# GpSimd's six wide products of a recurrence at other turns, and TensorE's rows of B ahead of the gate products

### What is the reference?

```python
def step(state, inp):
    dt_t, u_t, b_t, c_t, g_t = inp
    a = a_base[None] * (0.5 + g_t)[..., None]
    decay = jnp.exp(dt_t[..., None] * a)
    state = decay * state + dt_t[..., None] * b_t[:, None, :] * u_t[..., None]
    y_t = jnp.sum(state * c_t[:, None, :], axis=-1) + D_param * u_t
    return (state, y_t)
...
# then a router over 16 experts and a shared one: silu(x @ gate) * (x @ up), times the weight, @ down
```

### What does the change do?

GpSimd makes the wide product of turns 5, 14, 25, 34, 44 and 50 (before: 5, 47, 52, 56, 59 and 62), three or four turns ahead; the loads of their rows of B move with them. From turn 30 TensorE's row of B for the next VectorE turn is made at the end of the turn, after the sum and the side work and ahead of that turn's gate product; before, it was the first instruction of the turn that used it.

```diff
-POOL_DBU = {5: 2, 47: 43, 52: 48, 56: 53, 59: 56, 62: 59}
+POOL_DBU = {5: 2, 14: 11, 25: 22, 34: 31, 44: 40, 50: 46}
 BY_POOL = {ahead: q for q, ahead in POOL_DBU.items()}
-B_ROW_AT = {2: 47, 43: 52, 48: 56, 53: 59, 56: 62}
+B_ROW_AT = {2: 14, 11: 25, 22: 34, 31: 44, 40: 50}
 DVE_TURNS = [q for q in range(NQ) if q not in POOL_DBU]
...
-    return [p for p in DVE_TURNS if p > 1 and q == (p - 1 if p <= ONE_BANK else p)]
+    return [p for p in DVE_TURNS if p > 1 and p <= ONE_BANK and q == p - 1]
+
+
+def row_after(q):
+
+    return next((p for p in DVE_TURNS if p > q), None) if q >= ONE_BANK and q in DVE_TURNS else None
...
         if q < NQ:
             side_add("pe", q)
+            if row_after(q):
+                i_next, n_next = divmod(row_after(q), NS)
+                pe.append((f"b{n_next}", i_next))
...
                 side_work(q)
+                if row_after(q):
+                    if row_after(q) % NS == 0:
+                        pe.wait_ge(*upto("bc_lo", row_after(q) // NS))
+                    spread_b(row_after(q))
                 if q in EARLY_AT:
                     gate_product(EARLY_AT[q])
```

### What did one profiled run look like?

How to read it: one execution, slowest core, us unless ns; L and a number is a source line. 1 busy time by engine, 2 the same in 40 slices (tenths; PEclk the granted TensorE clock), 3 DMA queues, 4 the chain that set the end, 5 groups by cost and what they waited for, 6 DMA issues and landing times.

```text
span 620.4 us, 6656 instructions
## 1 busy us (share of the span) xinstructions
PE 551.6 (89%) x1860; PEld 312.9 (50%) x1860; DVE 518.3 (84%) x710; ACT 368.7 (59%) x644; POOL 410.6 (66%) x266
## 2 busy tenths in 40 slices
PE   6899998999989987988787679779998999899997
PEld 2443342576668533333322233334445588688885
DVE  0899997647879898999999999989897899577664
ACT  4843467876023499858656555656565567765553
POOL 2777883640050202699999989998988677575665
PEclk9899998998999989899999899889998999999999
DMA  7000004700220003232222232322222545334430
GB/s 268 0 1 1 2 0 160 322 0 2 69 69 1 1 0 98 89 101 83 71 76 77 93 91 97 110 97 86 89 93 75 197 145 166 108 120 125 124 110 17
DMA packets 24788, 53.29 MB, mean 86 GB/s; under 512 B 3057, under 2 KB 3345, under 8 KB 24241
## 3 DMA queue, kind: packets, MB, share of 16 engines
q1 hardware_dynamic: 24752, 52.88, 25.9%
HBM read 51.41 MB, written 1.46 MB: 85 GB/s over the span
## 4 chain that ended last, share of the span: by engine, by line
PE 53%; DVE 27%; POOL 6%; ACT 6%; issue 6%; DMA 1%; DVEq 0%; SPq 0%; POOLq 0%; ACTq 0%
PE ps L1257 22%; DVE arena L2232 10%; DVE arena L2205 5%; PE ps L1190 5%; POOL arena L2312 5%; PE ps L1044 2%; DVE arena L1916 2%; PE ps L1027 2%; PE ps L921 2%; PE ps L875 2%; PE ps L876 2%; PE ps L934 1%; PE ps L960 1%; PE ps L844 1%; PE ps L963 1%
## 5 line engine op out<-in xcount | busy, mean ns | idle before, releaser
L2312 POOL TENSOR_TENSOR arena<-arena 128x512 f32<-128x512 f32 (+1 forms) x120 | 218.1, 1842 | 35.6 <-DVE arena L2232 18.0
L2232 DVE TENSOR_TENSOR_SCAN arena<-ps,carry,arena 128x512 f32<-128x512 f32 x116 | 141.4, 1263 | 0.4 <-ACT ps L1722 0.4
L1722 ACT ACTIVATE ps<-arena,abase 128x512 f32<-128x512 f32 x128 | 88.1, 691 | 82.9 <-DVE arena L2232 82.7
L1190 PE MATMUL ps<-arena,core 128*128 128x512 f32 x256 | 126.2, 616 | 0.3 <-POOL arena L2312 0.2
L2479 POOL TENSOR_TENSOR h_lo<-arena,h_hi 128x512 fp32r<-128x512 f32 x68 | 88.6, 1304 | 45.6 <-ACT h_hi L1781 43.4
L1257 PE MATMUL ps<-x_parts,w_hi 128*128 128x512 f32 x208 | 83.2, 427 | 12.1 <-ACT arena L1765 6.8
L2205 DVE TENSOR_TENSOR arena<-ps,arena 128x1024 f32<-128x1024 f32 x58 | 69.7, 1203 | 8.7 <-PE ps L1297 8.6
L1190 PEld LDWEIGHTS ps<-arena,core 128*128 128x128 f32 x256 | 50.5, 198 | 37.5 <-issue 33.5
L2300 DVE TENSOR_TENSOR ps<-ps,arena 128x512 f32<-128x512 f32 x58 | 40.4, 697 | 29.3 <-PE ps L1257 24.7
L1257 PEld LDWEIGHTS ps<-x_parts,w_hi 128*128 128x128 f32 x208 | 39.4, 189 | 29.9 <-issue 10.7
L1781 ACT ACTIVATE h_hi<-arena 128x512 fp32r<-128x512 f32 x68 | 42.6, 626 | 15.4 <-DVE arena L2305 14.9
(11 more groups left out here) (290 smaller groups left out, 1127.8 us busy)
## 6 DMA issues: line engine op xcount, KB each, us to landing
arena<-c_rows SPq DMA_DIRECT2D x64, 256.0 KB, 3.1
arena<-weight_rows SPq DMA_DIRECT2D x64, 256.0 KB, 3.2
arena<-in_wB SPq DMA_DIRECT2D x2, 2048.0 KB, 12.4
arena<-in_wD SPq DMA_DIRECT2D x6, 384.0 KB, 4.0
b_row<-b_rows SPq DMA_DIRECT2D x6, 256.0 KB, 3.6
arena<-in_cstB SPq DMA_DIRECT2D x1, 1368.0 KB, 5.7
wC<-in_wC SPq DMA_DIRECT2D x1, 1056.0 KB, 17.3
x<-in_x SPq DMA_DIRECT2D x4, 256.0 KB, 4.9
```

The source lines that it names most:

```text
L1190: mm(bank(c + 2 * (i % 2)), CORE_("eye"), PRC[:, (2 * q + c) % PR_RING, :], start=False, stop=(n == NS - 1)).then_inc(*done(f"y{n}_{c}", i))
L1722: A(bank(6 + c), ch(DTG[:, c, :], i), ACT.Exp, scale=ABASE[:, c * NS + n:c * NS + n + 1]).then_inc(*done(f"dec{n}_{c}", i))
L2232: nc.vector.tensor_tensor_scan(ST[:, k % ST_RING, :], bank(6 + c), dbu_at(q)[:, c, :], CARRY[:, k:k + 1], ALU.mult, ALU.add).then_inc(*don ...
L2312: mul = lambda o, a, b: nc.gpsimd.tensor_tensor(o, a, b, ALU.mult)
```

### What were the times without the change?

| | us |
|---|---|
| median of 3 runs (lowest to highest) | 619.26 (617.64 to 624.27) |
| the profiled execution's own time | 622.43 |
| its span in the profile | 620.4 |
| busy in the span: TensorE, VectorE, ScalarE, GpSimd | 551.6, 518.3, 368.7, 410.6 |

### What was expected?

In the second recurrence VectorE was taken to set the pace up to 400 us, TensorE to bound 400 to 475 us. Sum: 619.3 - 3.6 - 4.1 + 1.0 = 612.6 us, range 606.5 to 619.0.

### Did it help?

Run time went up by 0.56%.

| | before | after |
|---|---|---|
| median (lowest to highest), us | 618.69 (617.64 to 624.27), 8 runs | 622.86 (619.36 to 623.81), 8 runs |
| profiled execution, us | 622.43 | 623.66 |
| its span, us | 620.4 | 621.7 |
| TensorE, VectorE, ScalarE, GpSimd busy, us | 551.6, 518.3, 368.7, 410.6 | 555.0, 517.7, 368.7, 409.0 |

The ratio is 1.0056, with a 95% interval of 1.0036 to 1.0077: a small loss, clear of noise. The two profiles show only 1.3 us of it, because the profiled execution of before was one of its slower ones (622.43 us against a median of 618.69). So the traces are read here for where time goes inside the recurrence, and the sizes are taken from the timed ratios.

A forecast was written before the change was run, and what follows sets the result against it.

The forecast's parts named there:

- The row one gate product earlier gives 4.1 us: From 400 us, earlier rows remove most of VectorE's 8.6 us waits; half of TensorE's 8.3 us idle counted, 4.1 us.
- Three products fewer on VectorE before turn 44 give 3.6 us: Up to turn 43, where VectorE is full, GpSimd also takes 14, 25 and 34: 3 x 1.203 = 3.6 us saved.
- GpSimd's 7.1 us are taken up by a lag of up to four turns, for about 1 us: GpSimd's 3 x 2.36 us extra before turn 44 is absorbed, as VectorE may run four turns ahead; cost about 1 us.
- VectorE gets products back where it idles: VectorE takes three products back among the last turns, where it idles 3 us per 25; no term in the sum.
- The strongest rival of the forecast, 622.8 us: GpSimd falls four turns behind, VectorE and TensorE wait; 7.1 us paid, 3.6 saved, no idle recovered: 622.8 us; no own chance.

### Why was the prediction wrong?

The forecast was 612.6 us, faster by over 1% as the likeliest; measured was 622.86 us against 618.69, slower by 0.56%. The main cause is that GpSimd had no room before turn 51 (before the change it was busy 24.55 of 25 us in 300 to 325 us and all of 375 to 400). It took five wide products of 2.36 us, those of turns 14, 25, 34, 44 and 50, fell up to 7.6 us behind VectorE (3.2 before), and TensorE's sums waited 12.4 us for it (0.2 before); VectorE then waited for TensorE's rows of B. With the rows of B placed as in the change, but only the product of turn 5 left to GpSimd, the kernel was 4.6 us faster than the changed one (ratios 0.9981 and 1.0056), though VectorE then has 6 us more to do.

- **The row one gate product earlier gives 4.1 us.** Right. With the rows alone moved the kernel took 616.12 us, 4.2 us less than before (0.9933, 0.9903 to 0.9964), and VectorE's waits for rows fell from 8.6 to 0.8 us. The 4.1 us were half of TensorE's idle time, and the half was a guess; that it met the 4.2 us so closely is luck.
- **Three products fewer on VectorE before turn 44 give 3.6 us.** The VectorE time was saved, the gain not kept. Turns 0 to 37 took 128.21 us for 130.75, 2.5 less; turns 37 to 51 took 1.9 more than before, and 5.6 more than with the rows alone moved. With 14, 25 and 34 added to GpSimd's old turns, and nothing given back, the gain of 2.5 us by turn 37 was followed by a loss of 3.9 in turns 37 to 51, and the kernel took 618.06 us against 616.12 with the rows alone: no gain, probably a small loss.
- **GpSimd's 7.1 us are taken up by a lag of up to four turns, for about 1 us.** This step failed. The three early products beside the old ones cost 1.9 us where the sum had them at -3.6 + 1.0, so the lag cost about 5.5 us, not 1 (an estimate from two ratios whose intervals overlap). Four turns is what the ring of states allows, some 14 us, and VectorE's scans indeed never waited on it. The slack is shorter where other work stands in the engines' order. TensorE sums turn q in turn q + 4; behind the sum stands the output product, and at three chunk ends (turns 18, 34 and 50) ScalarE's in-order copy of the sum stands ahead of the decays that VectorE needs next. A lag of 7.6 us at turn 34 cost 4.98 us at turn 38, about 2.8 of them by TensorE's half clock behind its wait: with the turns alone moved, lag and wait were the same (7.7 and 3.17 us), the clock stayed full, and VectorE waited 1.95 us there. With turn 34's product taken from GpSimd the wait at turn 38 was gone and one of 4.72 us came in turn 51; with the row made ahead of the sum, VectorE kept its advance to turn 50 (172.9 us behind turn 0, against 177.2) and turn 51 took 8.9 us. All three, changed kernel among them, ended turn 51 between 180.7 and 181.8 us behind turn 0, the kernel with the rows alone moved at 177.8. Moving the place of the wait brought VectorE to the end of turn 51 no sooner while GpSimd's work ahead of it stayed. Not all of the loss falls there: of the 4.6 us against the kernel whose GpSimd makes turn 5 alone, the traces show 0.8 by turn 51 and 2.9 in turns 51 to 63, where TensorE still was behind (2.4 us at its sum in turn 51) and its clock fell once more.
- **VectorE gets products back where it idles.** Also wrong, through the other half of the change. It idled there for the rows, and once the rows come earlier it waits 0.8 us for them: the idle time was counted both as a gain of the rows and as room for the products. With the rows moved, giving GpSimd 47, 52, 56, 59 and 62 is worth 3.0 us (618.66 us with VectorE making them, 616.12 with GpSimd; 0.48%, intervals just overlapping).

The two costs, 3.0 and 4.6 us, are two parts of the 7.6 us between the kernel with the rows alone moved and the changed kernel, and with the 4.2 us gained by the rows they make the 3.5 us measured, to rounding. A check that stands apart: moved alone, without the rows, the turns cost 6.6 us (1.0106, 1.0083 to 1.0128). How the 4.6 us divide among 14, 25, 34, 44 and 50 was not measured one by one. The strongest rival of the forecast, 622.8 us, had the time and the right engine; it priced the lag as GpSimd's 7.1 us less VectorE's 3.6, and it took the ring of four turns for the limit, which was never reached. It also had no gain from the rows, which brought 4.2 us, so that its time came out is luck.

### What carries over to other kernels?

Before work is moved to a helper engine, sum that engine's own work up to the next point where its lag must be paid; if it is already full there, a product of 1.2 us taken from the pacing engine costs 2.36 us on the helper and comes back as waits. Count the slack of such a pipeline at the tightest place, where side work of a third engine stands in order between the helper's result and the next input, and not by the depth of its ring. And when one change removes an idle time, that idle time is not room for another part of the same change.

### What did the runs show of the hardware?

A wait of 3.22 us on TensorE cost more than itself: in the 6 us behind it the granted clock was 0.50 (1.2 GHz), four matmuls of a sum took 3.78 us for 1.88 and two of the output product 1.91 for 1.02, together 2.8 us more. With the rows moved and GpSimd's products left at their old turns TensorE had no such wait there, and the clock of the same 6 us was 1.00:

```profile
381.00:387.00 6.00, 5.37 (x13) 1.91 (x11) 6.00 (x6) 4.33 (x8) 6.00 (x4) 1.00 0.47 156
```

Not every such wait lowers the clock: with the turns moved and the rows left where they were, TensorE waited 3.17 us ahead of the same sum, and the granted clock of the 6.5 us behind it was 1.00, the sum 1.98 us.

The mean granted clock of a whole execution differs too. Of nineteen executions of the kernel before, the three with 0.959 took 624.79 to 625.57 us, the six with 0.975 or more 617.13 to 618.45 us. Whether single waits caused the lower means is not shown.
